# The first products of tiles 2 and 3, moved from DVE to POOL

**Profiler page.** How to read it: one execution, slowest core, us unless ns; L and a number is a source line. 1 busy time by engine, 2 the same in 40 slices (tenths; PEclk the granted TensorE clock), 3 DMA queues, 4 the chain that set the end, 5 groups by cost and what they waited for, 6 DMA issues and landing times.

```text
span 478.6 us, 8926 instructions
## 1 busy us (share of the span) xinstructions
PE 442.3 (92%) x3302; PEld 371.4 (78%) x3302; DVE 409.3 (86%) x593; ACT 393.1 (82%) x742; POOL 371.2 (78%) x340
## 2 busy tenths in 40 slices
PE   8788898989999999999999999999999999989695
PEld 7678898978787878888787878888787777777542
DVE  3968897888989898998989898998989999997733
ACT  3979888989898988989898989989898978795321
POOL 3766798888879798887879798887878898988410
PEclk9799999999999999999999999999999999999999
DMA  6492747410323231312323131302322112130201
GB/s 190 142 367 67 242 133 242 141 38 24 131 69 133 68 132 45 114 41 77 125 66 133 67 132 47 121 36 77 122 68 89 66 68 66 46 111 0 90 10 56
DMA packets 20317, 47.79 MB, mean 100 GB/s; under 512 B 2673, under 2 KB 3153, under 8 KB 18610
## 3 DMA queue, kind: packets, MB, share of 16 engines
q1 hardware_dynamic: 19698, 46.64, 28.5%
q10 hardware_dynamic: 576, 0.59, 0.5%
HBM read 42.89 MB, written 4.33 MB: 99 GB/s over the span
## 4 chain that ended last, share of the span: by engine, by line
PE 60%; DVE 26%; ACT 6%; issue 5%; POOL 1%; DMA 1%; SPq 0%; POOLq 0%; DVEq 0%; ACTq 0%
DVE h_sb L889 18%; PE bx_ps L563 14%; PE y_ps L563 13%; PE at_ps L704 9%; PE at_ps L563 4%; PE pj_ps L563 3%; PE pj_ps L596 3%; PE pj_ps L671 3%; PE pj_ps L573 3%; DVE st_sb L823 2%; PE pj_ps L579 2%; ACT a_sb L459 2%; PE at_ps L688 2%; ACT prod_sb L473 2%; DVE prod_sb L813 1%
## 5 line engine op out<-in xcount | busy, mean ns | idle before, releaser
L415 POOL TENSOR_TENSOR h_sb<-h_sb,C_sb 128x512 f32<-128x512 f32 x256 | 321.2, 1276 | 40.8 <-DVE h_sb L889 39.2
L889 DVE TENSOR_TENSOR_SCAN h_sb<-a_sb,bx_ps 128x512 f32<-128x512 f32 x256 | 304.4, 1205 | 15.8 <-PE bx_ps L563 12.3
L459 ACT ACTIVATE a_sb<-delta_sb,A_sb 128x508 f32<-128x508 f32 (+3 forms) x304 | 189.0, 642 | 0.8 <-DVE delta_sb L790 0.5
L473 ACT ACTIVATE prod_sb<-dx_sb,BC_sb 128x512 f32<-128x512 f32 x240 | 170.2, 712 | 1.4 <-PE bx_ps L563 1.4
L563 PE MATMUL bx_ps<-ident_sb,prod_sb 128*128 128x128 f32 x1024 | 158.1, 278 | 13.3 <-DVE h_sb L889 10.5
L563 PEld LDWEIGHTS bx_ps<-ident_sb,prod_sb 128*128 128x128 f32 x1024 | 119.2, 142 | 63.2 <-issue 35.2
L563 PE MATMUL y_ps<-ident_sb,h_sb 128*128 128x128 f32 x1024 | 153.2, 273 | 0.1
L563 PEld LDWEIGHTS y_ps<-ident_sb,h_sb 128*128 128x128 f32 x1024 | 119.8, 141 | 0.8 <-issue 0.5
L388 POOL TENSOR_TENSOR rstd_sb<-ve_sb,mhalf_sb 128x1 f32<-128x1 f32 x48 | 26.3, 548 | 52.6 <-DVE ve_sb L829 51.4
L704 PE MATMUL at_ps<-F_sb,x2T_sb 128*128 128x512 f32 x96 | 49.1, 593 | 0.0
L823 DVE BATCH_NORM_STATS2 st_sb<-at_ps 128x6 f32<-128x512 f32 x24 | 16.7, 696 | 19.8 <-PE at_ps L688 13.9
(11 more groups left out here) (134 smaller groups left out, 428.5 us busy)
## 6 DMA issues: line engine op xcount, KB each, us to landing
C_sb<-c_spread SPq DMA_DIRECT2D x13, 1024.0 KB, 4.8
delta_sb<-in_factors SPq DMA_DIRECT2D x32, 256.0 KB, 4.1
xT_in<-in_xT SPq DMA_DIRECT2D x16, 256.0 KB, 5.2
x_in<-in_x SPq DMA_DIRECT2D x16, 256.0 KB, 5.4
ctxT_in<-in_ctxT SPq DMA_DIRECT2D x14, 256.0 KB, 2.9
ctx_in<-in_ctx SPq DMA_DIRECT2D x14, 256.0 KB, 2.7
out<-o_sb SPq DMA_DIRECT2D x14, 256.0 KB, 2.1
C_sb<-c_spread SPq DMA_DIRECT2D x2, 768.0 KB, 4.2
```

The lines of the kernel that those rows point to most:

```text
L415: nc.gpsimd.tensor_tensor(h, h, C_sb[:, v.i % 2, v.n, :], ALU.mult).then_inc(hc_ready, 1)
L459: nc.scalar.activation(a_sb[:, g % RA, 0:n, r, 1:], delta_sb[:, c, lanes(i)[0]:lanes(i)[-1] + 1, 1:], ACT.Exp, scale=A_sb[:, c, s:s + 1]). ...
L473: nc.scalar.activation(prod_sb[:, n % RP, r, :], dx_sb[:, j % IT, :], ACT.Copy, scale=BC_sb[:, j, s:s + 1]).then_inc(prod_ready, 1)
L889: nc.vector.tensor_tensor_scan(h_sb[:, k % RH, :], flat(a_sb[:, v.group % RA, v.n, :, :]), bx_ps[:, k % 2, :], 0.0, ALU.mult, ALU.add).the ...
```

**Timings so far.**

| what | value |
|---|---|
| time, median of 3 (range) | 481.47 us (480.77 to 481.79) |
| the profiled execution, its span | 480.39 us, 478.6 us |
| PE busy | 442.3 us (92%) |
| DVE busy | 409.3 us (86%) |
| ScalarE (ACT) busy | 393.1 us (82%) |
| POOL busy | 371.2 us (78%) |
| granted TensorE clock, mean | 0.991 |

**Task.**

```python
deltaBC = x @ W_dbc.T + b_dbc
delta = softplus(deltaBC[..., :128] @ W_dt.T + b_dt)
BX = delta[..., None] * Bmat[:, :, None, :] * x[..., None]   # 16 states
_, hs = associative_scan(combine, (exp(delta[..., None] * A), BX), axis=1)
y = einsum('blds,bls->bld', hs, Cmat) + D * x
...
x = layernorm(x + scan(x)); x = layernorm(x + xattn(x, ctx)); x = layernorm(x + mixed(x))
```

**Change tried.** The first-step products of tiles 2 and 3 are made by POOL, as dx times a column of B, after dx is there. DVE still makes those of tiles 0 and 1 from the bank. PE's first unit of such a lane waits for POOL's counter. In the program each POOL group stands behind POOL's multiply of h of the same slot: unit 8 for tile 2, unit 18 for tile 3; the first units that read the products are 14 and 27.

```diff
 def first_by_dve(i, j):
-    return i == j and j < IT
+    return i == j < 2
+
+def first_by_pool(i, j):
+    return i == j and 2 <= j < IT
...
 def products_by_act(n):
-    return Q * sum(no <= n and not first_by_dve(*v) for v, no in LANE_NO.items())
+    return Q * sum(no <= n and not first_by_dve(*v) and not first_by_pool(*v) for v, no in LANE_NO.items())
...
+            def first_products(t):          # POOL
+                pool.wait_ge(dx_ready, t + 1)
+                pool.wait_ge(bc_copied, t + 1)
+                n = LANE_NO[t, t]
+                if n >= RP:
+                    pool.wait_ge(bx_ready, max(UNIT_NO[i, C - 1, j] for (i, j), no in LANE_NO.items() if no == n - RP) + 1)
+                for r in range(Q):
+                    s = Q * (t % IT) + r
+                    nc.gpsimd.tensor_scalar(prod_sb[:, n % RP, r, :], dx_sb[:, t % IT, :], BC_sb[:, t, s:s + 1], None, ALU.mult
+                                            ).then_inc(pool_prod_ready, 1)
...
                     nc.gpsimd.tensor_tensor(h, h, C_sb[:, v.i % 2, v.n, :], ALU.mult).then_inc(hc_ready, 1)
+                for t in projected("delta_x", k):
+                    if first_by_pool(t, t):
+                        first_products(t)
...
-                if first_by_dve(i, j):
+                if first_by_dve(i, j) or first_by_pool(i, j):
                     return
...
+                elif v.c == 0 and first_by_pool(v.i, v.j):
+                    pe.wait_ge(pool_prod_ready, Q * (v.j - 1))
...
                 for t in projected("delta_x", k):     # DVE
-                    if first_by_dve(t, t):
-                        first_products(t)
                     delta_x(t)
```

More of the change, by code:

```diff
@@ L251, in decoder_layer @@
         fac_added, fsum_copied, F_ready = map(sem, ("fac_added", "fsum_copied", "F_ready"))
-        lo_copied, first_rest_ready = sem("lo_copied"), sem("first_rest_ready")
+        lo_copied, first_rest_ready, pool_prod_ready = sem("lo_copied"), sem("first_rest_ready"), sem("pool_prod_ready")
         lo_ready, bc_copied, ct_ready, ct_copied, z_ready, abs_done, spexp_done, spln_done, delta_ready = map(
```

**Forecast.** The prediction took a relay between engines to bound the early stretch, through ScalarE at tile 2 and DVE's products at tile 3. Sum: 481.47 - 1.32 = 480.15 us; predicted 480.2 us, between 478.8 and 481.6 us.

**Outcome.** Run time stayed within half a per cent, up by 0.44%.

The changed kernel took 483.94 us (median of 20 runs, 481.51 to 488.01) against 481.81 us (480.07 to 483.91, 20 runs): a ratio of 1.0044, 95% interval 1.0028 to 1.0060. It is slower by 2.1 us, where 480.2 us had been forecast. The profiled execution took 485.38 us, with a span of 483.6 us.

What follows compares the result with a forecast made beforehand.

Steps and rivals of the forecast that it cites:

- DVE's products at tile 3 were on the path: Around tile 3: four DVE products, 2.70 us, precede dx and PE; moving them gains PE's 1.32 us wait.
- a shift of PE is kept to the end: After tile 3: PE is nearly full, so the 1.32 us gain was expected to last to the kernel's end.
- nothing would change at tile 2: Around tile 2: PE's 1.77 us wait for dx is gained, then lost waiting for ScalarE's copy; counted as nothing.
- either price of POOL's products would fit: POOL, each tile: four products at 2.4 to 5.1 us fit within six to eight units after dx.
- The way to the slower side that the prediction named: POOL's scalar form at twice its dearest row, about 10 us for four: some 3 us stall, about 483.2 us.

**Why the prediction was wrong.**

**The cause of the slowdown.** The change loses 1.84 us in the stretch between tile 2's transposed delta and tile 4's bias matmul (33.53 us before, 35.37 after), against 2.1 us between the medians. In the stretch that is a sum of three terms: 1.66 us lost to a fall of TensorE's clock after tile 2, 1.5 us gained at tile 3 (1.32 us were forecast), and 1.7 us lost to POOL, whose products cost 1575 ns each. With only tile 2 moved the kernel took 483.07 us and lost 1.66 us of the stretch; with only tile 3 moved it took 482.09 us and lost 0.20 us. The two add up to 1.86 us of the stretch, and to 1.9 us of the medians (1.45 and 0.47 us above the 481.62 us that the kernel before took beside them). That the medians follow from the stretch alone is not shown. The changed kernel's 20 executions ran from 481.51 to 488.01 us; in the seven with a mean granted clock of 0.992 they took 481.5 to 482.9 us, no more than the kernel before usually took, and in the ten at 0.985 or below 483.6 to 488.0 us. A mean does not say where the clock fell, and only one execution was traced.

**That DVE's products at tile 3 were on the path, worth 1.32 us: right.** PE had stood idle for dx for that long. With them on POOL, PE's projection of tile 4 came 1.50 us earlier, measured from tile 2's delta, in the kernel with tile 3 alone moved. The wait in brackets understates it a little: groups of four transposes that follow each other start 0.44 us apart, though each is shown as 0.60 us long.

**That a shift of PE is kept to the end: right, as far as about 449 us.** From tile 4's bias matmul to PE's transposes of x_sb near the end, the kernels before and after and all six variants took the same 381.05 to 381.09 us. Behind that, a second fall of the clock, which the forecast had nothing for, cost 0.95 to 1.81 us in five of the eight traces, that of the changed kernel among them.

**That nothing would change at tile 2: this step failed.** The argument was that PE would win its 1.77 us wait for dx and lose it again at ScalarE's copy. That is what PE's timeline shows: it ran ahead and then waited 2.09 us for that copy. What was left out is the clock. Before, PE was idle for 1.77 us ahead of tile 3's projection and 0.07 us behind it, and the granted clock stayed at 1.00; with 2.09 us in one piece behind the projection, it was followed by a clock of 0.50, 1.2 GHz, and PE's work from the transpose of tile 3's C to its bias matmul took 6.16 us where it had taken 4.50 (43.45 to 49.61 after, 42.13 to 46.63 before). Moving the wait was not neutral. Filling it with 16 unused transposes, with only tile 2 moved, brought the time from 483.07 to 481.35 us and the same work back to 4.50 us (41.17 to 45.67). In all three traces with the wait left open the clock fell there; in the five in which it stood ahead of the projection or was filled, it did not. Why 2.09 us behind the projection brought the clock down and 1.77 us ahead of it did not is left open: the length of a wait alone does not decide it, as the last section shows. The Trainium skill, "TensorE: Matmul & The Clock Gate", section "What's actually happening", says that the throttled state is the default and that activity releases it. The trace after agrees as far as it goes: the clock was at 0.50 from 46 to 48 us, behind 2.09 us of idleness, and at 0.98 from 48 to 50 us, with PE busy all the time in both.

**That either price of POOL's products would fit: this step failed too, on the size of a term.** Four products were put at 2.4 to 5.1 us, between POOL's casts (606 ns each) and its two-operand multiplies (1276 ns). They took 6.20 us. The time to spare was put at six to eight units after dx (by the program it is six for tile 2 and nine for tile 3), and at five units for POOL's multiplies of h; those five units did not cover 6.20 us: PE waited 1.51 us for the first h behind tile 3's group, and the part behind tile 4's projection grew from 10.70 to 12.36 us. A price inside that range does fit: with the product written as a tensor times a broadcast column, one took 1044 ns and four 4.05 us, the wait for POOL was gone, and the kernel took 481.53 us, 2.4 us less than with the scalar form, and the same as before. The way to the slower side that the prediction named, a scalar form dearer than any row, is this one in kind; it was put at 10 us and 3 us of waiting, and 6.2 us with 1.51 us of waiting were already enough to cancel the gain. That it gave 483.2 us, close to the 483.94 us measured, is luck: it had the stall twice as long as it was, and no loss to the clock.

**The terms don't simply add.** With the wait at tile 2 filled in the changed kernel, the clock stayed up, but the wait for POOL grew from 1.51 to 2.76 us, and the kernel took 486.00 us. While POOL works without a gap, a faster PE only reaches it sooner. Only both remedies together, the wait filled and POOL's cheaper form, made the stretch shorter than before, 31.98 against 33.53 us: 1.55 us, against the 1.32 us forecast. The kernel with both still took 481.51 us, against 481.45 us for the kernel before beside it.

**What to carry to other kernels.**

Before work goes to another engine, look for a row of that very form on it; two forms of the same product differed by half, 1575 and 1044 ns, and a bracket from other forms of the engine missed the dearer one. Count also the engine's gaps in the stretch: POOL had 7.5 us of them between 37 and 66 us before, and was given 12.4 us of work. A wait that is moved from one place of PE to another is not neutral by itself: look at the granted clock behind it before counting it as nothing.

**What the runs showed of the hardware that was not expected.**

A per-partition scalar was dearer for POOL than a second tensor operand: 1575 ns for 128x512 f32 against 1044 ns with the same column read as a broadcast tensor, and 1278 ns with two full tensors. The Trainium skill, "GPSIMD Engine Reference", section "Engine selection", puts two-input operations at about twice VectorE's time and one-input ones at roughly line rate. If a tensor times a per-partition scalar counts as one input, the measurement goes the other way for it, and it decides: DVE's products, which read two tensors and multiply twice, took 2.70 us for four, POOL's scalar form 6.20 us (2.3 times as long) and its two-input form 4.05 us (1.5 times).

The clock also fell near the end in five of the eight traces: in the changed kernel, with the wait filled (1.72 us lost), with POOL's other form (1.59), with tile 2 alone moved (1.76) and with both remedies (0.95); not before, with tile 3 alone moved, or with tile 2 alone moved and the wait filled. In the changed kernel it was 0.57 from 454 to 462 us. There the same work, from PE's transposes of x_sb after the 1.15 us wait to the last ones that wait for ScalarE, took 20.11 us (452.33 to 472.44) against 18.30 us before (449.14 to 467.44) and 18.31 us with tile 3 alone moved. The waits ahead of the fall were the same, 1.15 and 0.69 us, in the traces with and without it. The same holds early, around a PE wait of 1.84 us that ends at about 18 us: the clock fell to 0.50 in seven traces, from 18 to 26 us in the changed kernel, and stayed at 1.00 in that of tile 2 alone with the fill. The stretch begins at 33.59 us in that one and at 34.08 to 35.87 us in the others. So a wait of the same length passed with and without a fall.

In the profiled execution of the changed kernel the 1.81 us near the end and the 1.3 us by which it was late before the change make up, with the 1.84 us of the stretch, the 5.0 us between the two spans. One execution of each kernel was traced, so whether the change makes that late fall more frequent is left open. The mean clocks hint at it: at 0.985 or below were ten of 20 executions of the changed kernel and five of the 52 of the kernel before that were timed beside the experiments. It is no more than a hint: with POOL's other form seven of 12 were, and the median was that of the kernel before. Left open too is why the changed kernel with the fill alone took 486 us, 4.4 us above the kernel before, when its traced stretch accounts for 1.4 us. All six of its executions were at 0.985 or below, the three slowest, 487.3 to 487.8 us, at 0.978.
